# Block numbers read by eights, eight gather buffers, and f32 rows turned in transpose mode in a two-layer graph kernel

**Trace summary.** How to read it: one execution, slowest core, us unless ns; L and a number is a source line. 1 busy time by engine, 2 the same in 40 slices (tenths; PEclk the granted TensorE clock), 3 DMA queues, 4 the chain that set the end, 5 groups by cost and what they waited for, 6 DMA issues and landing times. The chain is left out here.

```text
span 15787.8 us, 348657 instructions
## 1 busy us (share of the span) xinstructions
PE 10849.8 (69%) x87319; PEld 9597.2 (61%) x87320; DVE 9023.1 (57%) x28943; ACT 5981.5 (38%) x12819; POOL 6594.1 (42%) x6544
## 2 busy tenths in 40 slices
PE   3413555555555539999999996777777778877664
PEld 1212444444444439999999995666666667765553
DVE  7997555555555534444444444444677744446667
ACT  1201333333333314444444444333566622225553
POOL 0214777777777752222222220000466600017774
PEclk9655555566665569999999997888899988889997
DMA  4331333333333323333333333878666654443334
GB/s 137 112 106 33 59 60 60 60 59 60 59 60 59 60 41 97 97 97 97 97 97 97 97 93 97 154 150 155 158 171 171 170 90 79 78 78 87 86 87 84
DMA packets 1900247, 1494.15 MB, mean 95 GB/s; under 512 B 593919, under 2 KB 1704191, under 8 KB 1900023
## 3 DMA queue, kind: packets, MB, share of 16 engines
q1 hardware_dynamic: 1530231, 769.82, 21.0%
q0 software_dynamic: 313472, 685.18, 20.3%
q10 hardware_dynamic: 56448, 37.89, 0.8%
HBM read 868.86 MB, written 623.37 MB: 95 GB/s over the span
## 5 line engine op out<-in xcount | busy, mean ns | idle before, releaser
L717 POOL DMA_INDIRECT rec<-edge_dr,ixr x3328 | 3276.9, 985 | 1314.0 <-issue 868.4
L1629 ACT ACTIVATE big_a<-big_a,f_w 128x129 f32<-128x129 f32 (+1 forms) x5760 | 1743.6, 366 | 1284.2 <-DMA big_a<-hop_dr,j_wix 713.8
L1097 POOL DMA_INDIRECT big_a<-row_dr,wix x960 | 908.9, 947 | 2736.7 <-PE ps_e L1215 2654.7
L795 ACT ACTIVATE turned<-ps 128x1024 bf16<-128x1024 bf16 x832 | 851.3, 1023 | 3057.0 <-PE ps L822 3046.6
L820 PE MATMUL ps<-ident_b,hot_d 128*128 128x128 bf16 x3328 | 471.1, 291 | 2123.3 <-DVE dup L766 2123.3
L1573 POOL DMA_INDIRECT big_a<-hop_dr,j_wix x960 | 1095.8, 1141 | 1836.2 <-DVE j_wix L1580 1427.5
L1573 POOL DMA_INDIRECT big_a<-hop_dr,g_wix x960 | 999.1, 1041 | 1965.5 <-DVE g_wix L1580 1464.3
L820 PEld LDWEIGHTS ps<-ident_b,hot_d 128*128 128x128 bf16 x3328 | 266.4, 124 | 2329.0 <-DVE dup L766 2267.6
L837 PE MATMUL ps<-big_a,turned 128*128 x9984 | 1437.7, 301 | 0.1
L1645 PE MATMUL g_ps<-big_a,g_hot 128*128 128x129 f32 x7680 | 1105.0, 296 | 409.1 <-ACT big_a L1629 256.3
L1647 PE MATMUL j_ps<-j_hot,big_a 128*65 128x128 f32 x7680 | 1040.5, 289 | 476.6 <-ACT big_a L1629 318.7
(11 more groups left out here) (332 smaller groups left out, 24890.6 us busy)
## 6 DMA issues: line engine op xcount, KB each, us to landing
row_dr<-rows SPq DMA_DIRECT2D x832, 260.0 KB
hop_dr<-big_a SPq DMA_DIRECT2D x832, 258.0 KB, 4.9
hop_dr<-big_a SPq DMA_DIRECT2D x832, 130.0 KB, 4.7
big_a<-p_dr SPq DMA_DIRECT2D x960, 96.0 KB, 1.9
ring<-in_edges SPq DMA_DIRECT2D x202, 320.0 KB, 3.5
rec<-edge_dr,ixr POOLq DMA_INDIRECT x3328
edge_dr<-ring SPq DMA_DIRECT2D x101, 320.0 KB, 3.8
big_a<-row_dr,wix POOLq DMA_INDIRECT x960, 3.4
```

The lines of the kernel that those rows point to most:

```text
L717: pool.indirect_dma_start(rec[:, r, t, :], None, edge_dr, bass.IndirectOffsetOnAxis(ap=ixr[:, r, t:t + 1], axis=0)).then_inc(s_rec[r], 16)
L795: act.activation(turned_sb[:, r % 2, :, :], turned_ps[r % 2], ACT.Copy).then_inc(s_cp, 1)
L1097: pool.indirect_dma_start(gat[:, r, :, :].rearrange("p t w -> p (t w)"), None, row_dr, bass.IndirectOffsetOnAxis(ap=wix[:, r:r + 1], axis= ...
L1629: act.activation(wgt[:, r % RING, t, :], gat[:, r % RING, t, :], ACT.Copy, scale=f_w[:, bass.ds(k, 1), t]).then_inc(s_wgt, 1)
```

**Old kernel.**

| what | value |
| --- | --- |
| median of three runs | 15806.98 us |
| the profiled execution: its own time, its span | 15789.39 us, 15787.8 us |
| PE, DVE, ACT, POOL busy over the span | 69%, 57%, 38%, 42% |
| edge stage, 7000 to 8000 us | PE busy 999.40 us, granted clock 1.00, 266 gathers |
| spread `f`, 10500 to 11000 us | PE busy 397.76 us, clock 0.87, 289 steps, DMA 0.81 busy |
| gathered `g`, 11500 to 12000 us | PE 369.92, DVE 354.60, POOL 339.89 us busy, clock 0.96, 324 gathers, DMA 0.62 busy |
| spread `i`, 13000 to 13400 us | 237 steps, DVE idle 220.6 us for the block matmul |
| gathered `j`, 14400 to 15400 us | POOL 740.6 us busy, 648 gathers |

**Reference program.**

```python
edge_input = jnp.concatenate([x[row], x[col], edge_attr], axis=-1)   # row = src, col = dst
h = jax.nn.silu(edge_input @ eW1 + eb1)
m_ij = jax.nn.silu(h @ eW2 + eb2)
agg = jax.ops.segment_sum(m_ij, row, num_segments=x.shape[0])
node_input = jnp.concatenate([x, agg], axis=-1)
update = jax.nn.silu(node_input @ nW1 + nb1) @ nW2 + nb2
return x + update
...
def _spmm(row, col, val, v, n):
    return jax.ops.segment_sum(val[:, None] * v[col], row, num_segments=n)
for hop in range(2):
    h = x @ W                                   # 64 features for each hop
    agg, deg = (h, ones)
    for _ in range(hop + 1):
        agg = _spmm(row, col, edge_attr, agg, n)
        deg = _spmm(row, col, edge_attr, deg, n)
    y = jnp.where(deg > 0, agg / jnp.where(deg > 0, deg, 1.0), 0.0) + b
    outs.append(_adaptive_enc(y, fc, bf))
```

**Modification.** In the edge stage the four f32 tiles are turned by matmuls with the transpose flag, issued first in the accumulation group, the three bf16 products behind them. In `spread` TensorE reads 8 block numbers every two steps where it read 32 every eight. In `gathered` the gathers have eight buffers where they had four (the weighted rows move into room in `late`), eight PSUM banks are used, VectorE adds four steps behind its one-hots where it added two behind, and it reads 16 numbers every 16 steps where it read 8 every eight. The stages begin after a clearing of the semaphores.

```diff
@@ edge stage, pre1
+                    for t in range(R):
+                        pe.matmul(ps[:, PRE1 + r % 2, t * P:(t + 1) * P], gat[:, r, t, 0:D], ident[:, :], is_transpose=True,
+                                  start=(t == 0), stop=False, skip_group_check=True)
                     for s in range(3):
-                        pe.matmul(ps[:, PRE1 + r % 2, :], pt[:, r, s, :], turned_sb[:, r % 2, :], start=(s == 0), stop=False, skip_group_check=True)
-                    for t in range(R):
-                        last = pe.matmul(ps[:, PRE1 + r % 2, t * P:(t + 1) * P], gat[:, r, t, 0:D], ident[:, :], start=False, stop=True, skip_group_check=True)
+                        last = pe.matmul(ps[:, PRE1 + r % 2, :], pt[:, r, s, :], turned_sb[:, r % 2, :], start=False, stop=(s == 2), skip_group_check=True)
                     last.then_inc(s_z, 1)
@@ spread, TensorE
-                        blocks = None
                         for r in range(LONG):
                             at = i * LONG + r
...
-                            if blocks is None:
-                                blocks = numbers(pe, d_row, (b * P + i * LONG) * CH, LONG * CH, NBR - 1)
-                            products(k, r, blocks[r * CH:(r + 1) * CH])
+                            if r % 2 == 0:
+                                blocks = numbers(pe, d_row, (b * P + at) * CH, 2 * CH, NBR - 1)
+                            products(k, r, blocks[r % 2 * CH:(r % 2 + 1) * CH])
@@ gathered
-                LONG, BACK = 2 * RING, 2
-                wix = sb(name + "_wix", [P, 2, RING], i32, stack=st)
-                gat = from_tail(0, RING * R * width).rearrange("p (k t w) -> p k t w", k=RING, t=R)
-                wgt = from_tail(RING * R * width, RING * R * width).rearrange("p (k t w) -> p k t w", k=RING, t=R)
+                LONG, AHEAD, BACK = 4 * RING, 2 * RING, RING
+                wix = sb(name + "_wix", [P, 2, AHEAD], i32, stack=st)
+                gat = from_tail(0, AHEAD * R * width).rearrange("p (k t w) -> p k t w", k=AHEAD, t=R)
+                wgt = d_lists[:, 0:RING * R * width].rearrange("p (k t w) -> p k t w", k=RING, t=R)
...
-                            wait(pool, s_wgt, (k - RING + 1) * ON_ACT)
+                            wait(pool, s_wgt, (k - AHEAD + 1) * ON_ACT)
...
-                            wait(pool, s_wgv, k - RING + 1)
+                            wait(pool, s_wgv, k - AHEAD + 1)
...
-                            wait(pe, s_add, k - RING + 1)
+                            wait(pe, s_add, k - 7)
...
+        semaphores_done()
         spread("f", hop1_dr, big_b, 0, 2 * FO, True)
```

More of the change, by code:

```diff
@@ L71, in gnn @@
     WINDOWS = (n_edges + (R - 1) * NBR * NBR) // R
-    GF = up((WINDOWS + NBR * (P - 1)) // P, 8)
+    GF = up((WINDOWS + NBR * (P - 1)) // P, 16)
     GP = GF // 8
@@ L82, in gnn @@
     NQ = NB // 4
-    assert GP <= P and NB <= P and CHUNKS % RING == 0 and GF % RING == 0 and C % LOAD == 0 and P * C > n_edges
+    assert GP <= P and NB < P and CHUNKS % RING == 0 and GF % RING == 0 and C % LOAD == 0 and P * C > n_edges
     assert (NBR + 5 + P // KS) * KS * RADIX + 6144 < (1 << 20) - 2048 and C <= TILES
@@ L126, in gnn @@
         d_all = sb("d_all", [P, TILES], i32)
-        d_row = d_all[0:1, :]
+        d_row = d_all[0:1, 0:TILES]
         starts = sb("starts", [P, 2, NBR])
-        late = sb("late", [P, TILES // 2 + 3 * GF])
+        WGT = RING * R * (2 * FO + 1)
+        late = sb("late", [P, 2 * GF + max(TILES // 2 + GF, WGT)])
         late_at = [0]
@@ L134, in from_late @@
             return late[:, late_at[0] - words:late_at[0]]
+        windows = from_late(GF).bitcast(i32)
+        s_row = from_late(GF).bitcast(i32)[0:1, :]
         dlo = from_late(TILES // 2).bitcast(bf16)
-        windows = from_late(GF).bitcast(i32)
         sgrp = from_late(GF)
-        s_row = from_late(GF).bitcast(i32)[0:1, :]
+        d_lists = late[:, 2 * GF:2 * GF + max(TILES // 2 + GF, WGT)]
         def numbers(eng, row, first, n, most):
@@ L525, in _ @@
                      v.tensor_copy(ident_b[:, :], ident[:, :]))
-                link(v.tensor_copy(d_row, low[0:1, :]))
+                link(v.tensor_copy(d_all[0:1, 0:TILES], low[0:1, :]))
             @block.scalar
@@ L1556, in gathered @@
                                                                            sem(name + "_zeroed"), sem(name + "_turn"))
-                s_gat = [sem(f"{name}_gathered{r}") for r in range(RING)]
+                s_gat = [sem(f"{name}_gathered{r}") for r in range(AHEAD)]
                 ON_ACT = R - 1
@@ L1565, in gather @@
                             k = i * LONG + r
-                            if r % RING == 0:
-                                pool.wait_ge(s_wix, i * (LONG // RING) + r // RING + 1)
+                            if r % AHEAD == 0:
+                                pool.wait_ge(s_wix, i * (LONG // AHEAD) + r // AHEAD + 1)
                                 pool.sem_inc(s_turn, 1)
-                            wait(pool, s_wgt, (k - RING + 1) * ON_ACT)
+                            wait(pool, s_wgt, (k - AHEAD + 1) * ON_ACT)
                             pool.sem_inc(s_turn, 1)
-                            wait(pool, s_wgv, k - RING + 1)
+                            wait(pool, s_wgv, k - AHEAD + 1)
                             pool.sem_inc(s_turn, 1)
-                            pool.indirect_dma_start(gat[:, r % RING, :, :].rearrange("p t w -> p (t w)"), None, table,
-                                                    bass.IndirectOffsetOnAxis(ap=wix[:, r // RING, r % RING:r % RING + 1], axis=0)).then_inc(s_gat[r % RING], 16)
+                            pool.indirect_dma_start(gat[:, r % AHEAD, :, :].rearrange("p t w -> p (t w)"), None, table,
+                                                    bass.IndirectOffsetOnAxis(ap=wix[:, r // AHEAD, r % AHEAD:r % AHEAD + 1], axis=0)).then_inc(s_gat[r % AHEAD], 16)
                     looped(pool, GF // LONG, gather)
@@ L1579, in window @@
                     def window(q, half):
-                        v.tensor_copy(wix[:, half, :], windows[:, bass.ds(q * RING, RING)]).then_inc(s_wix, 1)
+                        v.tensor_copy(wix[:, half, :], windows[:, bass.ds(q * AHEAD, AHEAD)]).then_inc(s_wix, 1)
                     for half in range(2):
@@ L1590, in one_hot @@
                                         iota_n[:, :].unsqueeze(1).to_broadcast([P, R, P]), ALU.is_equal).then_inc(s_hot, 1)
-                        v.wait_ge(s_gat[r % RING], i * (LONG // RING * 16) + (r // RING + 1) * 16)
-                        v.tensor_scalar(wgt[:, r % RING, R - 1, :], gat[:, r % RING, R - 1, :], f_w[:, bass.ds(k, 1), R - 1], None, ALU.mult).then_inc(s_wgv, 1)
+                        v.wait_ge(s_gat[r % AHEAD], i * (LONG // AHEAD * 16) + (r // AHEAD + 1) * 16)
+                        v.tensor_scalar(wgt[:, r % RING, R - 1, :], gat[:, r % AHEAD, R - 1, :], f_w[:, bass.ds(k, 1), R - 1], None, ALU.mult).then_inc(s_wgv, 1)
                     def add(k, r, block_):
@@ L1596, in add @@
                         if by_rows:
-                            row, sums = into[:, bass.ds(block_, 1), :].rearrange("p a f -> p (a f)"), ps[:, r % RING, 0:width]
+                            row, sums = into[:, bass.ds(block_, 1), :].rearrange("p a f -> p (a f)"), ps[:, r % 8, 0:width]
                         else:
-                            row, sums = into[:, bass.ds(block_, 1), :].rearrange("p a f -> p (a f)"), ps[0:width, r % RING, 0:P]
+                            row, sums = into[:, bass.ds(block_, 1), :].rearrange("p a f -> p (a f)"), ps[0:width, r % 8, 0:P]
                         wait(v, s_add, k)
@@ L1605, in chunk @@
                         first, last = isinstance(i, int) and i == 0, isinstance(i, int) and i > 0
-                        skip = BACK if first else 0
                         for r in range(LONG):
@@ L1610, in chunk @@
                             if r == 0:
+                                skip = BACK if first else 0
                                 blocks = [None] * skip + numbers(v, s_row, i * LONG - BACK + skip, LONG - skip, NBR)
-                            if r % RING == RING - 1 and not last:
-                                window(i * (LONG // RING) + r // RING + 2, r // RING)
+                            if r % AHEAD == AHEAD - 1 and not last:
+                                window(i * (LONG // AHEAD) + r // AHEAD + 2, r // AHEAD)
                             if not (first and r < BACK):
@@ L1625, in chunk @@
                             k = i * LONG + r
-                            act.wait_ge(s_gat[r % RING], i * (LONG // RING * 16) + (r // RING + 1) * 16)
+                            act.wait_ge(s_gat[r % AHEAD], i * (LONG // AHEAD * 16) + (r // AHEAD + 1) * 16)
                             wait(act, s_ag, k - RING + 1)
                             for t in range(ON_ACT):
```

(9 more changed lines are left out.)

**Forecast.** The prediction took TensorE to bound the edge stage, GpSimd's gathers and buffer waits the gathered stages, and TensorE's reads to hold the spread stages; 410 + 250 + 250 = 910 us saved gave 14900 us, range 14650 to 15250.

**Outcome.** The kernel now needs 5.5% less time.

The changed kernel takes 14930.42 us (median of four runs, 14925.11 to 14934.34) against 15805.4 us for the one before. The ratio is 0.9449, with a 95% interval of 0.9437 to 0.9461: 875 us less.

A forecast was written before the change was run, and what follows sets the result against it.

The forecast's parts named there:

- 410 us for the edge stage: Edge stage: halving four of twelve f32 products saves some 0.43 us a step, times 960 steps, 410 us.
- 250 for the gathered stages: Gathered stages: eight buffers and half as many reads, about 1.37 us in g, 1.44 in j; worth 160 and 95 us.
- 250 for the spread stages: Spread stages: 1.5 us won per eight steps, 208 times, about 250 us; range nothing to 450 us.
- The step from the node stage: Edge stage: node-stage times of 1.97 us for transposes, 3.78 for products mean transpose mode costs about half.
- all on the path: Edge stage: the whole 410 us saved on TensorE, busy 999.4 of 1000 us, was to shorten the kernel.
- GpSimd's 1.34 and 1.44 us a step as the floor: Gathered stages: GpSimd needs 1.04 to 1.14 us for a gather plus 0.3 us around it; the rest is buffer waits.
- a read of eight at 1 to 1.5 us, mostly hidden: Spread stages: TensorE's shorter read hides behind 1.05 us of products and a 0.39 us block matmul.
- only f would be held near a DMA limit: Spread stages: the 250 us gain was taken with f held near its DMA limit, 0.81 busy.
- The way to slower: Spread stages: reads with fixed cost near 1.9 us, unhidden, add 1000 us against 660 won, 16150 us; slower given 0.05.

**Why the prediction was right, and where its terms were off.**

The forecast was 14900 us, and 14930 us were measured. The total was close because three errors cancelled, which is luck: the forecast had 410 us for the edge stage, 250 for the gathered stages and 250 for the spread stages; the traces show 344, 347 and 168.

**The main cause.** The change is 875 us faster because three stages each lost what bound them. In the edge stage TensorE was busy 3615 of 3619 us, and turning the four f32 tiles in transpose mode took half of their time away. In the gathered stages the steps were held mainly by the depth of the gather buffers in g (with four buffers back it loses 168 us of its 190) and by slow register reads of VectorE in j (with those back it loses 107 us of its 157). In the spread stages TensorE no longer stops 2.7 us every eight steps for a register read; that gave 168 us, and then the stores held both stages.

**Edge stage: mechanism right, term too large.** The step from the node stage, where eight transposes took 1.97 us and eight products 3.78, to a saving of 0.43 us a step holds: in the steps without a wait it was 0.45 (3.76 to 3.31 us), and with the flag left off but the new order kept the stage took 3620.0 us, as before. What failed is the words "all on the path". VectorE reads four block numbers every four steps in 0.96 us and issues nothing meanwhile; behind a step of 3.76 us this was hidden, behind 3.31 us it made TensorE wait for the bf16 one-hot in one step of four, and such a step took 3.68 us. With that read placed after the first one-hot the stage took 3187.7 us in place of 3275.7 and the kernel 14848.02 us: 432 us saved in the stage against the forecast's 410. That read starts one before a multiple of four; by the lengths below, eight numbers from such a multiple take 0.60 us, so a start further back might have hidden it too. No run tried that. The Trainium skill, "TensorE: Matmul & The Clock Gate", section "Terms", calls transpose mode four times faster for FP32. Here it is twice: 0.44 us for four tiles against 0.89 (starts of the turned tiles to the start of the next group in either timeline).

**Gathered stages: right direction, 97 us too small, and the reason only half seen.** The forecast gave the gain to eight buffers and to half as many reads, with GpSimd's 1.34 and 1.44 us a step as the floor. The steps are now 1.36 and 1.40 us. But the two stages had different limits. With four gather buffers and the rest of the change kept, g lost 168 us of its 190 and j only 16 of its 157. With eight buffers, but VectorE's reads of eight starting two numbers off a multiple of four, j lost 107 us and g 35. Neither the number of reads nor the distance of the sums was the reason: reads of eight that start on a multiple of four, four steps behind, gave 1303 and 1327 us; reads of twelve that start on one, two steps behind, 1316 and 1331. It was that a read of eight by VectorE lasted 1.85 us when it started off such a multiple, while 8, 12 and 16 numbers that started on one took 0.60, 0.85 and 1.10 us. In j, whose gathered rows are 65 words and not 129, taking that stop away was worth most; in g the depth was, and with the whole change ScalarE's longest wait for a gather (700 us of stage g) fell from 3.9 to 0.9 us, with four buffers only to 2.8. Why the same stop costs 107 us in j and 35 in g is not shown.

**Spread stages: the read was worth more than forecast, the stage gave less.** The forecast took a read of eight at 1 to 1.5 us, mostly hidden, and 1.2 us won per eight steps (250 us over 208). TensorE's reads of 32 lasted 2.7 us in f and its reads of eight 0.98 in f and 0.81 in i. Freed from everything else they are worth 281 us in stage i alone: 1372.8 us with reads of 32, 1092.0 with reads of eight, both with half the rows stored. That is 2.7 us per eight steps, over twice the forecast: TensorE is idle for 168 us less, and busy for 113 us less at a granted clock that went from 0.89 to 1.00. With all rows stored i gave 88.3 us and f 80.0. The step that failed is that only f would be held near a DMA limit. Stage i, whose DMA engines were busy 0.46, had the same one: a step stores 512 rows, and both stages end at 1.6 us a step, f at 160 GB/s with 516-byte rows and i at 83 GB/s with 260-byte rows. Twice as many row buffers only doubled the landing, from 5.7 to 11.2 us; half the rows let the stage go to 1.31 us a step. The limit counts rows, and a busy share of 0.55 did not show it. The Trainium skill, "DMA: Bandwidth & Descriptors", section "Why small descriptors are slow (HBM only)", names costs that each packet bears whatever its size, one of them about three cycles beside 32 bytes a cycle. The trace agrees that a row has a price of its own, but not that it is so small: by that figure a 516-byte row would take about 1.7 times as long as a 260-byte one (an estimate from the page), and here both took 1.6 us for 512. The same page, section "Specifications", puts line rate at 512 B or more; the 516-byte rows here moved no faster a row than the 260-byte ones.

**The way to slower.** It would have needed a read with a fixed cost near 1.9 us. Such reads exist in this kernel (1.85 us for eight numbers on VectorE), but their length came from where they start. TensorE's start at multiples of eight and lasted 0.81 to 0.98 us. The Trainium skill, "DMA: Bandwidth & Descriptors", section "Latency and other measured facts", gives a floor of about 600 ns for this instruction; SyncE's reads of four numbers, aligned, took 298 ns here, so the floor is lower.

What stays open: why a read that starts off a multiple of four is slow (starts at multiples of four were all fast, those at 8i - 2 and 4i - 1 slow, so a multiple of two is not enough); what part the eight PSUM banks have, which every run kept (in j the two halves taken away singly cost 16 and 107 us of 157, and the other 34 went to neither); and whether rows in the store limit are counted by the queue or by the engines behind it.

**What to carry to other kernels.**

Find what bounds each stage before adding up savings, and after a stage's bound is lowered look for the stop that the old bound used to hide; here a 0.96 us register read came out of hiding, and moving it behind the next one-hot gave 82 us more. A register read like these should start on a multiple of four words of its list, even if it then reads numbers that nobody needs (twelve from a multiple took 0.85 us, eight off one 1.85), and short reads belong behind issued matmuls. For stores of short rows count rows in a step, not bytes or the busy share of the DMA engines.

**What the runs showed of the hardware that was not expected.**

- VectorE's register reads from one row: 0.96 us for 4 numbers that start one before a multiple of four and 1.85 us for 8 that start two before one, about 0.22 us a number more for each of the four added; 0.60, 0.85 and 1.10 us for 8, 12 and 16 that start on one, 0.06 us a number. The count matters too: six numbers from the row's start took 0.83 us in the kernel before (one read in stage g), more than eight do. All of these fit 0.1 us, 0.25 us for each four read from a multiple of four, and some 0.22 us for each number outside such a four or in a read that starts off one (an estimate from these lengths).
- Stores of 512 rows took 1.6 us a step whether a row had 260 or 516 bytes. With twice as many under way the DMA engines' busy share in stage i went from 0.55 to 0.76 and the bytes stayed at 83 GB/s, so that share is no measure of how much more the queue can move.
- A 2.7 us stop of TensorE every eight steps cost more than itself: the stage's granted clock was 0.87 to 0.89 with it and 0.99 to 1.00 without.
